# A five-stage transformer kernel: experts, second attention and last layer in one block, with operands loaded ahead

## The chip, the cores and the metric

The kernel runs on one core of a Trainium2 chip. The metric is the device time of one execution in microseconds, as the median of several runs. The core has a matmul engine (TensorE, PE in the rows), VectorE (DVE), ScalarE (ACT), GpSimd (POOL) and SyncE (SP), which here only issues DMA transfers; each runs its own instruction stream and meets the others at semaphores. Matmuls read from the on-chip memory SBUF and write to the accumulator memory PSUM.

## What is computed

`x` is 16 batches of 512 tokens with 512 features. All of it is float32, and every layer adds its gated result to `x`:

```python
x = x + tanh(g_xattn[0]) * cross_attention(layernorm(x), ctx, Wq, Wkv, Wo, ...)   # 16 heads
x = x + tanh(g_ffn[0])   * experts(layernorm(x), Wg, bg, We, be)                  # one of 8 experts for each token
x = x + tanh(g_xattn[1]) * one_head_attention(layernorm(x), ctx, ctx, L1_Wq, L1_bq)
x = x + tanh(g_ffn[1])   * quantized_linear(layernorm(x), weight, bias)
```

The experts are `relu(x @ We[e] + be[e]) * p` with the expert `e` that the gate chooses. The last layer rounds its input to 255 steps whose size is `max(abs(input)) / 127` over all 8192 tokens, so that it can't begin before the whole of the layer ahead is done; its weights are -1, 0 or 1.

## The kernel before

The program is a row of stages, each a Python function that opens a block of its own (`nc.Block()`), into which it writes the streams of the five engines:

- `constants` and `prepare` (to about 210 us): the weights are split into high and low parts, and the keys and values of both attentions are made and stored to device memory (`fold_keys`, `v1_pairs`).
- `attend_and_route` (to about 1008 us): first attention and gate; each token's row is scattered to `routed`, sorted by expert.
- `run_experts` (L1366 to L1553): 71 tiles of 128 sorted tokens. SyncE loads a tile `x[k]` and its bias row into one of 8 buffers, 7 tiles ahead; ScalarE normalizes, TensorE turns the tile (L1535) and multiplies it with the expert's weights in three passes (L120 to L122), VectorE and ScalarE add the bias, clip and mix. VectorE measures the new row, GpSimd makes the scale and the offset of the next norm out of it, and then scatters the rows by an indirect DMA (L1429) to `results`, in the tokens' order. Most of the 71 tiles run in a loop of 8 tiles.
- `attend_context` (L1561 to L1846): the second attention, 16 batches of 4 tiles. SyncE loads a batch `x3` (1028 KB), its keys and its values. GpSimd normalizes the tiles into `xn` (L1648), TensorE turns them (L1688), ScalarE and VectorE copy them out of PSUM, TensorE makes the scores (L1697). The softmax and the product with the values follow. For the last layer ScalarE squares the rows, VectorE takes the largest square (L1801), GpSimd makes `istd3` (L1661) and `offset3` (L1664).
- `quantized_layer` (L1849 to L1969): VectorE reduces the largest ratio of all tokens in four small steps (L1899 to L1905), TensorE turns it over (L1948), VectorE reduces (L1907), GpSimd takes the root (L1889), VectorE makes the step sizes, scales and offsets (L1909 to L1918). Then 32 pairs of tiles go through ScalarE (L1967), TensorE (turn L1944), VectorE (round L1924), TensorE (L1957), VectorE (L1934) and out.

A stage ends in this way. A function of the block waits where a transfer must have landed:

```python
            for k in range(BUFFERS):
                pool.wait_ge(stored[k], 16 * len(range(k, SLOTS, BUFFERS)))
```

then every engine passes the block's end, where it drains and meets the others, and then, for `run_experts` among others, the callback of `Memory` clears the stage's semaphores and lets all engines meet a second time (L52 to L54):

```python
        self.nc.clear_and_free_semaphores(self.sems)
        self.nc.all_engine_barrier()
```

`attend_context` begins with its callback for the same (L1605). The 8 expert weights lie in the `slots` at the top of SBUF until `run_experts` is over; `x3` is allocated once they are given up. The order of the transfers is that in which SyncE's stream is written; nothing reorders it. Of the lines in the rows, L54 is the line of the second meeting, L1369 is the end of the block of `run_experts`, L1564 that of `attend_context`.

Of the kernel before, what the change touches and what calls it, by code (L numbers as in the profile page):

```python
# [5 lines left out]
F32 = mybir.dt.float32  # L6
# [8 lines left out]
P = 128  # L15
# [41 lines left out]
def wait(eng, sem, n):  # L57

    if not isinstance(n, int) or n > 0:
        eng.wait_ge(sem, n)  # L60
# [1305 lines left out]
def run_experts(nc, t, consts, keep, experts):  # L1366


    with ExitStack() as ctx:  # L1369
# [26 lines left out]
        ctx.callback(mem.clear_semaphores)  # L1396
        block = ctx.enter_context(nc.Block())
# [13 lines left out]
        def _(pool):  # L1411
            pool.iota(pad_row[:], [[P, SLOTS]], base=0, channel_multiplier=1).then_inc(zeros_made, 1)
# [20 lines left out]
            for k in range(BUFFERS):  # L1433
                pool.wait_ge(stored[k], 16 * len(range(k, SLOTS, BUFFERS)))
# [119 lines left out]


# [5 lines left out]
def attend_context(nc, t, consts, keep, x3):  # L1561


    with ExitStack() as ctx:  # L1564
        mem = Memory(nc, ctx, "context_")
        BANKS = 3
        minus_half = mem.sbuf("minus_half", [P, TILES])
        xn = mem.sbuf("xn", [P, TILES, D])
        x_t = mem.sbuf("x_t", [P, CHUNKS, SEQ])
        keys = mem.sbuf("keys", [P, 2, CHUNKS, KEYS])  # L1570
        key_bias = keep["key_bias"]
        values = mem.sbuf("values", [P, 2, 2, D], F32R)
# [15 lines left out]
            "filled", "xn_ready", "turned", "copied_act", "copied_dve", "scored", "scores_ready", "scores_turned",  # L1588
# [4 lines left out]
        keys_loaded, values_loaded = [[mem.sem(f"{n}{k}") for k in range(2)] for n in ("keys_loaded", "values_loaded")]  # L1593
# [11 lines left out]
        ctx.callback(mem.clear_semaphores)  # L1605
        block = ctx.enter_context(nc.Block())

        @block.sync
        def _(sp):
            def load_x(b):  # L1610

                wait(sp, x_loaded[b % AHEAD], 16 * (b // AHEAD))
# [29 lines left out]
        def _(pool):  # L1642
            def normalize(b, tiles=range(TILES)):
                pool.wait_ge(x_loaded[b % AHEAD], 16 * (b // AHEAD + 1))
                for i in tiles:
                    n = TILES * b + i
                    wait(pool, S["turned"], n - TILES + 1)
# [19 lines left out]
            pool.memset(minus_half[:], -0.5).then_inc(S["filled"], 1)  # L1667
            normalize(0)
            normalize(1)
            pool.wait_ge(S["filled"], 1)  # L1670
# [9 lines left out]
            pool.wait_ge(S["offset3_made"], BATCHES)  # L1680
# [166 lines left out]


def quantized_layer(nc, t, consts, keep, x3):  # L1849


    with ExitStack() as ctx:
# [3 lines left out]
        bias_row = mem.sbuf("bias_row", [P, D])  # L1856
        top, largest, unit, per_unit, gain, half = [mem.sbuf(n, [P, 1]) for n in (
            "top", "largest", "unit", "per_unit", "gain", "half")]
# [6 lines left out]
        S = {n: mem.sem(n) for n in ("row_loaded", "row_scaled", "filled", "rated", "spread_out", "tops_turned", "reduced", "step", "scaled", "turned", "rounded",  # L1865
# [5 lines left out]
        block = ctx.enter_context(nc.Block())  # L1871

        @block.sync
        def _(sp):
            sp.dma_start(bias_row[:], t["L1_ffn_bias"].partition_broadcast(P)).then_inc(S["row_loaded"], 16)
# [8 lines left out]
        def _(pool):  # L1884
            pool.memset(half[:], 0.5).then_inc(S["filled"], 1)
            pool.wait_ge(S["filled"], 1)
# [11 lines left out]
        def _(dve):  # L1898
            dve.tensor_tensor(ratio[:], keep["largest"][:], keep["istd3"][:], ALU.mult).then_inc(S["rated"], 1)  # L1899
# [8 lines left out]
            dve.wait_ge(S["row_loaded"], 16)  # L1908
            dve.tensor_scalar(bias_row[:], bias_row[:], consts["gates"][:, 3:4], None, ALU.mult).then_inc(S["row_scaled"], 1)  # L1909
# [52 lines left out]
        def _(act):  # L1962
            act.wait_ge(S["step"], 5)
# [8 lines left out]
def flamingo(nc, t):  # L1972
    with ExitStack() as ctx:
# [8 lines left out]
        with ExitStack() as first:  # L1982
# [4 lines left out]
            start = first_batch(early, slots)  # L1987
            prepare(nc, hold, t, consts, keep, slots, start)
            attend_and_route(nc, hold, t, consts, keep, slots, experts, start)
            run_experts(nc, t, consts, keep, experts)  # L1990
        x3 = mem.sbuf("x3", [P, BATCHES * TILES, RESULT])
        attend_context(nc, t, consts, keep, x3)
        quantized_layer(nc, t, consts, keep, x3)
# [23 lines left out]
```

## Time and profile before

| what | value |
|---|---|
| median of 3 runs | 1540.11 us (1538.57 to 1540.85) |
| the profiled execution | 1542.0 us |
| its span, first to last instruction | 1540.2 us |
| mean granted TensorE clock | 0.959 of full speed |
| TensorE busy | 1418.4 us, 92% of the span |
| VectorE, ScalarE, GpSimd busy | 1059.5, 776.3, 673.7 us |
| moved by DMA | 213.40 MB, 139 GB/s on average |

All times of rows are microseconds from the span's start. The times of the runs are some 1.8 us above a span, since they hold what lies around it. A granted clock of 0.50 is 1.2 GHz and of 1.00 is 2.4 GHz.

### The profile page before, as it was taken

The page shows a single profiled execution, that of the slowest core. Times are in us where ns is not written, and L with a number is a line of the kernel's source. Part 1 is how long each engine was busy: PE and PEld are TensorE (multiplying, and loading weights), DVE is VectorE, ACT ScalarE, POOL GpSimd, SP SyncE. Part 2 cuts the span into 40 slices and gives each one's busy share as a digit, 9 for nine tenths or more (in the row PEclk, how much of TensorE's full clock was granted, in tenths as well). Part 3 has the DMA queues.
Part 4 walks back from the last instruction along what each step waited for, and adds up shares of the span by engine and source line. Part 5 has one row for each costly group of instructions (what it writes and reads, how often), then busy time and mean ns, then how long its engine had stood idle before and what let it go on. Part 6 is the DMA issues. An engine that isn't in the chain of part 4 may idle for free. (4 is left out here: it accounts for less than half of the span.)

```text
span 1540.2 us, 26313 instructions
## 1 busy us (share of the span) xinstructions
PE 1418.4 (92%) x7479; PEld 1045.0 (68%) x7490; DVE 1059.5 (69%) x2166; ACT 776.3 (50%) x1711; POOL 673.7 (44%) x1063
## 2 busy tenths in 40 slices
PE   7999978999999999999999998469999956999598
PEld 6888855777777777777777775358877744766365
DVE  5586745666667666677666675658878852899698
ACT  3321124555556555556555554535555532777554
POOL 0022232454343554333454332626666653554486
PEclk9999988999999999999999998779999987999799
DMA  6889860112111212111212104558777747664055
GB/s 204 237 281 306 277 197 20 46 70 75 52 41 64 74 67 74 58 45 51 74 67 74 66 14 137 203 162 238 233 232 236 229 144 233 209 193 113 35 205 205
DMA packets 105732, 213.40 MB, mean 139 GB/s; under 512 B 9728, under 2 KB 24064, under 8 KB 105664
## 3 DMA queue, kind: packets, MB, share of 16 engines
q1 hardware_dynamic: 94864, 176.96, 37.0%
q0 software_dynamic: 10800, 35.60, 5.9%
q8 instruction: 34, 0.56, 0.1%
q14 instruction: 34, 0.28, 0.1%
HBM read 132.34 MB, written 80.19 MB: 138 GB/s over the span
## 5 line engine op out<-in xcount | busy, mean ns | idle before, releaser
L945 ACT ACTIVATE attend_weights<-attend_score,attend_shift 120x512 f32<-120x512 f32 x256 | 172.8, 693 | 68.9 <-DVE attend_shift L1076 68.9
L1314 POOL TENSOR_SCALAR attend_minus_mean<-attend_row_sum 128x1 f32<-128x1 f32 x64 | 16.2, 253 | 340.4 <-DVE attend_x L1161 340.3
L1076 DVE TENSOR_REDUCE attend_shift<-attend_score 120x4 f32<-120x2048 f32 x64 | 146.0, 2282 | 2.9 <-PE attend_score L821 2.9
L1048 DVE TENSOR_TENSOR attend_x_t_lo<-attend_turns,attend_x_t_hi 128x512 fp32r<-128x512 f32 x128 | 86.7, 687 | 74.2 <-ACT attend_x_t_hi L927 74.2
L927 ACT ACTIVATE attend_x_t_hi<-attend_turns 128x512 fp32r<-128x512 f32 x128 | 74.7, 600 | 97.6 <-PE attend_turns L784 97.5
L120 PE MATMUL experts_sums<-expert_w,experts_x_t_lo 128*128 x284 | 119.3, 420 | 0.3 <-DVE experts_x_t_lo L1469 0.3
L122 PE MATMUL experts_sums<-expert_w,experts_x_t_hi 128*128 x284 | 112.7, 397 | 0.0
L121 PE MATMUL experts_sums<-expert_w,experts_x_t_hi 128*128 x284 | 112.6, 397 | 0.0
L120 PE MATMUL attend_sums<-wo_hi,attend_out_t_lo 128*128 128x512 f32 x256 | 103.9, 406 | 5.5 <-DVE attend_out_t_lo L1069 5.2
L120 PE MATMUL attend_sums<-attend_x_t_hi,wq_lo 128*128 128x512 f32 x256 | 106.6, 417 | 1.4 <-DVE attend_x_t_lo L1048 1.4
L120 PE MATMUL attend_sums<-wg_hi,attend_x_t_lo 128*128 128x512 f32 x256 | 106.3, 415 | 0.8 <-DVE attend_x_t_lo L1048 0.8
L1429 POOL DMA_INDIRECT results<-experts_x,experts_to x71 | 80.4, 1132 | 56.4 <-DVE experts_moments L1480 31.9
L121 PE MATMUL attend_sums<-wg_lo,attend_x_t_hi 128*128 128x512 f32 x256 | 101.7, 397 | 0.0
L122 PE MATMUL attend_sums<-wg_hi,attend_x_t_hi 128*128 128x512 f32 x256 | 101.6, 397 | 0.0
L122 PE MATMUL attend_sums<-attend_x_t_hi,wq_hi 128*128 128x512 f32 x256 | 101.6, 397 | 0.0
L121 PE MATMUL attend_sums<-attend_x_t_lo,wq_hi 128*128 128x512 f32 x256 | 101.5, 396 | 0.0
L122 PE MATMUL attend_sums<-wo_hi,attend_out_t_hi 128*128 128x512 f32 x256 | 100.8, 394 | 0.0
L121 PE MATMUL attend_sums<-wo_lo,attend_out_t_hi 128*128 128x512 f32 x256 | 100.7, 393 | 0.0
L1161 DVE SCALAR_TENSOR_TENSOR attend_x<-attend_sums,gates,attend_x 128x512 f32<-128x512 f32 x64 | 48.0, 750 | 72.3 <-PE attend_sums L122 71.7
L1525 ACT ACTIVATE experts_inner<-experts_inner 128x512 f32<-128x512 f32 x71 | 44.9, 632 | 99.1 <-DVE experts_inner L1491 99.1
L784 PEld LDWEIGHTS attend_turns<-ident,attend_xn 128*128 128x128 f32 x512 | 61.0, 144 | 40.7 <-issue 14.8
L784 PE MATMUL attend_turns<-ident,attend_xn 128*128 128x128 f32 x512 | 76.0, 283 | 12.7 <-POOL attend_xn L1328 5.3
(281 smaller groups left out, 3936.7 us busy)
## 6 DMA issues: line engine op xcount, KB each, us to landing
experts_x<-routed SPq DMA_DIRECT2D x71, 258.0 KB, 3.6
experts_bias<-in_L_ffn_be SPq DMA_DIRECT2D x71, 256.0 KB, 4.1
x<-results SPq DMA_DIRECT2D x16, 1028.0 KB, 7.7
attend_x<-in_x SPq DMA_DIRECT2D x16, 1024.0 KB, 5.6
out_x<-x SPq DMA_DIRECT2D x32, 512.0 KB, 2.8
raw<-in_x SPq DMA_DIRECT2D x8, 1024.0 KB, 8.4
prepare_raw<-in_x SPq DMA_DIRECT2D x8, 1024.0 KB, 8.5
expert_raw<-in_L_ffn_We SPq DMA_DIRECT2D x8, 1024.0 KB, 7.5
```

Of the source, the lines that this page charges most:

```text
L120: pe.matmul(out, left_lo, right_hi, start=first, stop=False)
L121: pe.matmul(out, left_hi, right_lo, start=False, stop=False)
L122: return pe.matmul(out, left_hi, right_hi, start=False, stop=last)
L784: last = pe.transpose(turns[:, bank, c, :], source[:, c * P:(c + 1) * P], consts["ident"][:])
L927: act.activation(out, turns[:, bank], ACT.Copy).then_inc(S[done], 1)
L945: act.activation(weights[0:KEYS, m % 2, g, :], score[0:KEYS, g, :], ACT.Exp, bias=shift[0:KEYS, m % 2, g:g + 1], accum_out=total[0:KEYS, m ...
L1048: dve.tensor_tensor(lo, turns[:, bank], hi.bitcast(F32), ALU.subtract).then_inc(S["turn_done"], 1)
L1076: dve.tensor_reduce(shift[0:KEYS, m % 2, :], score[0:KEYS], AX_X, ALU.max, negate=True).then_inc(S["shifted"], 1)
L1161: dve.scalar_tensor_tensor(x1[:, odd, i, 0:D], sums[:, bank, :], consts["gates"][:, 0:1], x[odd][:, i, :], ALU.mult, ALU.add, accum_out=ro ...
L1314: pool.tensor_scalar(minus_mean1[:, i:i + 1], row_sum1[:, i:i + 1], -1.0 / D, None, ALU.mult).then_inc(S["mean1_made"], 1)
L1429: pool.indirect_dma_start(t["results"], bass.IndirectOffsetOnAxis(ap=to[:, k:k + 1], axis=0), x[k][:, 0:RESULT], None).then_inc(stored[k], 16)
L1525: act.activation(inner[k % 2][:], inner[k % 2][:], ACT.Relu).then_inc(clipped, 1)
```

## The change

The three last stages share one block, opened in `flamingo`. The two meetings between `run_experts` and `attend_context`, the clearing of their semaphores, and the two meetings between `attend_context` and `quantized_layer` are gone; what has to be kept in order is kept by waits on single semaphores. SyncE, not GpSimd, waits for the 71 scatters. The tiles for keys, values, the last layer's bias row and two constants have SBUF of their own from the start of `run_experts`, so that the first two keys and values and the bias row are loaded while the experts run; `x3` is placed over the experts' weights. The first batch of `x3` comes in four transfers of one tile with a semaphore each, the others in one as before. In the last layer the scales and offsets are made ahead of the scaled bias row and `gain`, and ScalarE waits for the first two alone. Buffers that belonged to the first batch of `attend_and_route` are given back before `run_experts`, so that buffers of the experts lie at other addresses.

```diff
+def later_state(nc, mem):
+    S = {n: mem.sem("later_" + n) for n in ("row_loaded", "filled")}
+    S["keys_loaded"], S["values_loaded"] = [[mem.sem(f"later_{n}{k}") for k in range(2)] for n in ("keys_loaded", "values_loaded")]
+    return {"keys": mem.sbuf("context_keys", [P, 2, CHUNKS, KEYS]), "values": mem.sbuf("context_values", [P, 2, 2, D], F32R),
+            "bias_row": mem.sbuf("quantized_bias_row", [P, D]), "minus_half": mem.sbuf("minus_half", [P, TILES]),
+            "half": mem.sbuf("half", [P, 1]), "sems": S,
+            "x3": nc.alloc_sbuf_tensor_at("x3", [P, BATCHES * TILES, RESULT], F32,
+                                          offset=Slots.TOP - BATCHES * TILES * RESULT * 4)}
...
-def run_experts(nc, t, consts, keep, experts):
+def run_experts(nc, block, t, consts, keep, experts, later):
...
-        ctx.callback(mem.clear_semaphores)
-        block = ctx.enter_context(nc.Block())
...
         def _(pool):
+            pool.memset(later["minus_half"][:], -0.5).then_inc(later["sems"]["filled"], 1)
+            pool.memset(later["half"][:], 0.5).then_inc(later["sems"]["filled"], 1)
...
-            for k in range(BUFFERS):
-                pool.wait_ge(stored[k], 16 * len(range(k, SLOTS, BUFFERS)))
...
+        return [(stored[k], 16 * len(range(k, SLOTS, BUFFERS))) for k in range(BUFFERS)]
...
-            load_x(0)
             load_keys(0)
-            load_x(1)
             load_keys(1)
             load_values(0)
+            load_values(1)
+            sp.dma_start(later["bias_row"][:], t["L1_ffn_bias"].partition_broadcast(P)).then_inc(later["sems"]["row_loaded"], 16)
+            for done, n in stored:
+                sp.wait_ge(done, n)
+            for i in range(TILES):
+                sp.dma_start(x3[:, i, :], t["results"][RESULTS_AT + P * i:RESULTS_AT + P * (i + 1), :]).then_inc(first_loaded[i], 16)
+            load_x(1)
             load_x(2)
-            load_values(1)
             load_x(3)
...
             def normalize(b, tiles=range(TILES)):
-                pool.wait_ge(x_loaded[b % AHEAD], 16 * (b // AHEAD + 1))
+                if b > 0:
+                    pool.wait_ge(x_loaded[b % AHEAD], 16 * x_loads(b))
                 for i in tiles:
                     n = TILES * b + i
+                    if b == 0:
+                        pool.wait_ge(first_loaded[i], 16)
                     wait(pool, S["turned"], n - TILES + 1)
...
-            pool.wait_ge(S["offset3_made"], BATCHES)
...
         def _(dve):
+            dve.wait_ge(attended["istd3_made"], BATCHES)
+            dve.wait_ge(attended["largest_made"], COUNT)
             dve.tensor_tensor(ratio[:], keep["largest"][:], keep["istd3"][:], ALU.mult).then_inc(S["rated"], 1)
...
-            dve.wait_ge(S["row_loaded"], 16)
-            dve.tensor_scalar(bias_row[:], bias_row[:], consts["gates"][:, 3:4], None, ALU.mult).then_inc(S["row_scaled"], 1)
...
             dve.reciprocal(per_unit[:], unit[:]).then_inc(S["step"], 1)
+            dve.wait_ge(S["step"], 2)
+            dve.wait_ge(attended["offset3_made"], BATCHES)
+            dve.tensor_scalar(scale[:], keep["istd3"][:], per_unit[:], None, ALU.mult).then_inc(S["step"], 1)
+            dve.tensor_scalar(offset[:], keep["offset3"][:], per_unit[:], None, ALU.mult).then_inc(S["step"], 1)
+            dve.wait_ge(later["sems"]["row_loaded"], 16)
+            dve.tensor_scalar(bias_row[:], bias_row[:], consts["gates"][:, 3:4], None, ALU.mult).then_inc(S["row_scaled"], 1)
             dve.tensor_scalar(gain[:], unit[:], keep["w_scale"][:], consts["gates"][:, 3:4], ALU.mult, ALU.mult
                               ).then_inc(S["step"], 1)
-            dve.wait_ge(S["step"], 3)
-            dve.tensor_scalar(scale[:], keep["istd3"][:], per_unit[:], None, ALU.mult).then_inc(S["step"], 1)
-            dve.tensor_scalar(offset[:], keep["offset3"][:], per_unit[:], None, ALU.mult).then_inc(S["step"], 1)
             dve.wait_ge(S["step"], 5)
...
         def _(act):
-            act.wait_ge(S["step"], 5)
+            act.wait_ge(S["step"], 4)
...
+            later = later_state(nc, early)
+            block = first.enter_context(nc.Block())
+            stored = run_experts(nc, block, t, consts, keep, experts, later)
+            S = attend_context(nc, block, t, consts, keep, later, stored)
+            quantized_layer(nc, block, t, consts, keep, later, S)
```

The instructions move in two places. The first is SyncE's stream, from its last transfer for the experts on; a row is a DMA transfer with its destination and source, and the branches are the ends of blocks. Before:

```order
L1447 DMA experts_bias<-in_L_ffn_be 128x512
L1404 REGISTER_ALU
L1404 COMPARE_AND_BRANCH
L1369 UNCONDITIONAL_BRANCH
L1608 UNCONDITIONAL_BRANCH
L1613 DMA x<-results 128x4x514
L1618 DMA context_keys<-fold_keys 128x480
L1613 DMA x<-results 128x4x514
L1618 DMA context_keys<-fold_keys 128x480
L1623 DMA context_values<-v_pairs 120x1024
L1613 DMA x<-results 128x4x514
L1623 DMA context_values<-v_pairs 120x1024
```

and in the changed kernel:

```order
L1457 DMA experts_bias<-in_L_ffn_be 128x512
L1414 REGISTER_ALU
L1414 COMPARE_AND_BRANCH
L1620 UNCONDITIONAL_BRANCH
L1629 DMA context_keys<-fold_keys 128x480 x2
L1634 DMA context_values<-v_pairs 120x1024 x2
L1640 DMA quantized_bias_row<-in_L_ffn_bias 128x512
L1644 DMA x_6918<-results 128x514 x4
L1624 DMA x_6918<-results 128x4x514 x4
```

Five transfers stand ahead of the first batch of `x3` (`x_6918` is its name here), which is now four rows of 128x514.

The second place is VectorE at the start of the last layer, from the reduced maximum on. Before:

```order
L1907 TENSOR_REDUCE quantized_top<-quantized_sums 128x1
L1909 TENSOR_SCALAR quantized_bias_row<-quantized_bias_row,gates 128x512
L1911 TENSOR_SCALAR quantized_unit<-quantized_largest 128x1
L1913 RECIPROCAL quantized_per_unit<-quantized_unit 128x1
L1914 TENSOR_SCALAR quantized_gain<-quantized_unit,w_scale,gates 128x1
L1917 TENSOR_SCALAR quantized_scale<-istd,quantized_per_unit 128x64
L1918 TENSOR_SCALAR quantized_offset<-offset,quantized_per_unit 128x64
```

and in the changed kernel:

```order
L1921 TENSOR_REDUCE quantized_top<-quantized_sums 128x1
L1923 TENSOR_SCALAR quantized_unit<-quantized_largest 128x1
L1925 RECIPROCAL quantized_per_unit<-quantized_unit 128x1
L1928 TENSOR_SCALAR quantized_scale<-istd,quantized_per_unit 128x64
L1929 TENSOR_SCALAR quantized_offset<-offset,quantized_per_unit 128x64
L1931 TENSOR_SCALAR quantized_bias_row<-quantized_bias_row,gates 128x512
L1932 TENSOR_SCALAR quantized_gain<-quantized_unit,w_scale,gates 128x1
```

The bias row and `gain` moved from ahead of scale and offset to behind them.

## Rows read from the trace of the kernel before

**Rows 1.** The page, part 1: busy time of each engine, share of the span, instructions.

```profile
PE 1418.4 (92%) x7479; PEld 1045.0 (68%) x7490; DVE 1059.5 (69%) x2166; ACT 776.3 (50%) x1711; POOL 673.7 (44%) x1063
```

**Rows 2.** Windows: PE, PEld, DVE, ACT, POOL busy (instructions), granted clock, DMA share, GB/s.

```profile
1015.00:1259.00 244.00, 237.26 (x1132) 189.52 (x1132) 193.77 (x425) 131.76 (x212) 153.07 (x277) 0.99 0.76 223
1259.00:1281.08 22.08, 0.01 (x1) 0.01 (x1) 0.18 (x1) 0.00 (x0) 5.00 (x10) 0.52 0.33 111
...
1302.00:1430.00 128.00, 126.30 (x624) 86.63 (x623) 114.40 (x260) 93.66 (x285) 60.62 (x105) 1.00 0.55 162
1449.74:1537.00 87.26, 85.12 (x502) 55.61 (x512) 77.49 (x64) 46.94 (x62) 69.80 (x32) 0.97 0.48 185
```

**Rows 3.** Timeline of TensorE: start, duration, engine, line, what [idle before <- releaser].

```profile
1254.65 0.40 PE L122 MATMUL experts_sums<-expert_w,experts_x_t_hi 128*128 x1
1281.08 3.93 PE L1688 MATMUL context_turns<-ident,context_xn 128*128 128x128 f32 x16 [26.02 <-POOL context_xn L1648]
1285.83 5.99 PE L1697 MATMUL context_score_bank<-context_x_t,context_keys 128*120 128x512 f32 x8 [0.83 <-issue]
```

**Rows 4.** Timeline of GpSimd around the end of the experts.

```profile
1263.95 1.09 POOL L1429 DMA_INDIRECT results<-experts_x,experts_to  x1 [0.77 <-POOL experts_x L1425]
1274.88 0.10 POOL L1667 MEMSET context_minus_half<- 128x4 f32 x1 [9.84 <-POOLq L54]
1280.26 3.02 POOL L1648 TENSOR_SCALAR context_xn<-x 128x512 f32<-128x512 f32 x4 [5.28 <-DMA x<-results]
```

**Rows 5.** DMA issues from 1263.9 to 1266: count and us to landing.

```profile
results<-experts_x,experts_to POOLq DMA_INDIRECT x1, 3.8
```

**Rows 6.** Line L1369, the end of the experts' block: duration ns min/median/max, start.

```profile
L1369 POOLq COMPARE_BRANCH  x1: 38/38/38, 1267.9 to 1267.9; - x1
L1369 POOLq DRAIN  x1: 5868/5868/5868, 1268.1 to 1268.1; - x1
```

**Rows 7.** Timeline of SyncE's queue at the same place.

```profile
1245.33 0.33 SPq L1447 DMA_DIRECT2D experts_bias<-in_L_ffn_be  x1
...
1274.87 0.39 SPq L1613 DMA_DIRECT2D x<-results  x1
```

**Rows 8.** DMA issues from 1263 to 1275.5: KB each, us to landing.

```profile
x<-results SPq DMA_DIRECT2D x1, 1028.0 KB, 5.3
```

**Rows 9.** Line L1443, 71 loads of 258 KB for the experts: from issue to landing.

```profile
DMA to landing us min/median/max: 2.6/3.6/5.3
```

**Rows 10.** Window while the first batches of `x` arrive: as rows 2.

```profile
1279.00:1280.00 1.00, 0.00 (x0) 0.00 (x0) 0.00 (x0) 0.00 (x0) 0.00 (x0) 0.50 1.05 389
```

**Rows 11.** Windows of TensorE alone: busy, granted clock, DMA share, GB/s.

```profile
1290.50:1291.00 0.50, 0.50 (x2) 0.97 1.00 230
...
1454.00:1454.50 0.50, 0.50 (x3) 0.63 0.00 0
```

**Rows 12.** Timeline of GpSimd within the experts' loop.

```profile
1241.13 1.09 POOL L1429 DMA_INDIRECT results<-experts_x,experts_to  x1 [0.80 <-issue]
1242.29 0.23 POOL L1421 TENSOR_SCALAR experts_spread<-experts_moments 128x1 f32<-128x1 f32 x1
```

**Rows 13.** Timelines of GpSimd, VectorE and ScalarE at the start of the last layer.

```profile
1440.54 1.01 POOL L1661 TENSOR_TENSOR istd<-context_spread,context_minus_half 128x4 f32<-128x4 f32 x1
...
1444.94 0.55 POOL L1889 TENSOR_TENSOR quantized_largest<-quantized_top,quantized_half 128x1 f32<-128x1 f32 x1 [1.95 <-DVE quantized_top L1907]
...
1442.93 0.23 DVE L1899 TENSOR_TENSOR quantized_ratio<-largest,istd 128x64 f32<-128x64 f32 x1 [2.03 <-PEq L54]
...
1446.76 0.48 DVE L1909 TENSOR_SCALAR quantized_bias_row<-quantized_bias_row,gates 128x512 f32<-128x512 f32 x1 [1.98 <-DMA quantized_bias_row<-in_L_ffn_bias]
1447.16 0.15 DVE L1911 TENSOR_SCALAR quantized_unit<-quantized_largest 128x1 f32<-128x1 f32 x1
...
1447.42 0.25 DVE L1914 TENSOR_SCALAR quantized_gain<-quantized_unit,w_scale,gates 128x1 f32<-128x1 f32 x1
...
1448.17 2.93 ACT L1967 ACTIVATE quantized_scaled<-x,quantized_offset,quantized_scale 128x512 f32<-128x512 f32 x4 [7.99 <-DVE quantized_offset L1918]
```

More of the change, by code:

```diff
@@ L1553, in _, with attend_context @@
             tiles_in_turn(pe, tile)
+        return [(stored[k], 16 * len(range(k, SLOTS, BUFFERS))) for k in range(BUFFERS)]
 WEIGHT_COUNT = float(D * D)
 ROUNDER = 1.5 * 2 ** 23
-def attend_context(nc, t, consts, keep, x3):
+def attend_context(nc, block, t, consts, keep, later, stored):
     with ExitStack() as ctx:
@@ L1566, in attend_context @@
         BANKS = 3
-        minus_half = mem.sbuf("minus_half", [P, TILES])
+        x3, keys, values, minus_half = [later[n] for n in ("x3", "keys", "values", "minus_half")]
         xn = mem.sbuf("xn", [P, TILES, D])
         x_t = mem.sbuf("x_t", [P, CHUNKS, SEQ])
-        keys = mem.sbuf("keys", [P, 2, CHUNKS, KEYS])
         key_bias = keep["key_bias"]
-        values = mem.sbuf("values", [P, 2, 2, D], F32R)
         scores = mem.sbuf("scores", [P, SEQ])
@@ L1592, in attend_context @@
         x_loaded = [mem.sem(f"x_loaded{k}") for k in range(AHEAD)]
-        keys_loaded, values_loaded = [[mem.sem(f"{n}{k}") for k in range(2)] for n in ("keys_loaded", "values_loaded")]
+        first_loaded = [mem.sem(f"first_loaded{i}") for i in range(TILES)]
+        keys_loaded, values_loaded = later["sems"]["keys_loaded"], later["sems"]["values_loaded"]
         def row(n):
@@ L1603, in batch, with x_loads @@
             return slice(TILES * b, TILES * (b + 1))
-        ctx.callback(mem.clear_semaphores)
-        block = ctx.enter_context(nc.Block())
+        def x_loads(b):
+            return b // AHEAD + (b % AHEAD > 0)
         @block.sync
@@ L1610, in load_x @@
             def load_x(b):
-                wait(sp, x_loaded[b % AHEAD], 16 * (b // AHEAD))
+                wait(sp, x_loaded[b % AHEAD], 16 * (x_loads(b) - 1))
                 sp.dma_start(x3[:, batch(b), :], t["results"][RESULTS_AT + SEQ * b:RESULTS_AT + SEQ * (b + 1), :].rearrange(
@@ L1665, in scale_of @@
                                    ALU.mult).then_inc(S["offset3_made"], 1)
-            pool.memset(minus_half[:], -0.5).then_inc(S["filled"], 1)
             normalize(0)
             normalize(1)
-            pool.wait_ge(S["filled"], 1)
+            pool.wait_ge(later["sems"]["filled"], 2)
             for j in range(BATCHES + 2):
@@ L1846, in _, with quantized_layer @@
                     largest_of(TILES * (j - 2) + 3)
-def quantized_layer(nc, t, consts, keep, x3):
+        return S
+def quantized_layer(nc, block, t, consts, keep, later, attended):
     with ExitStack() as ctx:
@@ L1855, in quantized_layer @@
         PAIRS = COUNT // 2
-        bias_row = mem.sbuf("bias_row", [P, D])
-        top, largest, unit, per_unit, gain, half = [mem.sbuf(n, [P, 1]) for n in (
-            "top", "largest", "unit", "per_unit", "gain", "half")]
+        x3, bias_row, half = later["x3"], later["bias_row"], later["half"]
+        top, largest, unit, per_unit, gain = [mem.sbuf(n, [P, 1]) for n in ("top", "largest", "unit", "per_unit", "gain")]
         ratio, top_wide = mem.sbuf("ratio", [P, COUNT]), mem.sbuf("top_wide", [P, P])
@@ L1864, in quantized_layer @@
         sums = mem.psum("sums", [P, 2, 2, D])
-        S = {n: mem.sem(n) for n in ("row_loaded", "row_scaled", "filled", "rated", "spread_out", "tops_turned", "reduced", "step", "scaled", "turned", "rounded",
+        S = {n: mem.sem(n) for n in ("row_scaled", "rated", "spread_out", "tops_turned", "reduced", "step", "scaled", "turned", "rounded",
                                      "summed", "biased", "mixed", "stored")}
@@ L1869, in rows @@
             return x3[:, 2 * n:2 * n + 2, 0:D]
-        block = ctx.enter_context(nc.Block())
         @block.sync
         def _(sp):
-            sp.dma_start(bias_row[:], t["L1_ffn_bias"].partition_broadcast(P)).then_inc(S["row_loaded"], 16)
             out = t["out"].rearrange("b (i p) d -> p (b i) d", p=P)
@@ L1884, in _ @@
         def _(pool):
-            pool.memset(half[:], 0.5).then_inc(S["filled"], 1)
-            pool.wait_ge(S["filled"], 1)
             pool.wait_ge(S["reduced"], 1)
@@ L1986, in flamingo @@
             experts = expert_state(early, slots)
[L1987 to L1993, printed above, removed]
+            with ExitStack() as begun:
+                start = first_batch(Memory(nc, begun), slots)
+                prepare(nc, hold, t, consts, keep, slots, start)
+                attend_and_route(nc, hold, t, consts, keep, slots, experts, start)
+            later = later_state(nc, early)
[3 more added lines that the diff above has]
+            quantized_layer(nc, block, t, consts, keep, later, S)
 _INS = ['x', 'ctx_1024', 'g_xattn', 'g_ffn', 'L0_xattn_Wq', 'L0_xattn_bq', 'L0_xattn_Wkv', 'L0_xattn_bkv',
```

2 lines of the change are left out of this document (1 added, 1 removed).

## The prediction, written before the changed kernel had run

> **What bounds the kernel now.** I read the page's busy shares first: TensorE is busy for 92% of the span [rows 1], so that only the rest, and the places where it runs at a low clock, can be had without taking work off it. The windows by stage show where those places are [rows 2]. In the experts TensorE is busy for 237.3 of 244 us and in the steady part of the second attention for 126.3 of 128 us, at full clock. Between the two it does nothing for 22 us and more, at a granted clock of 0.52. The change removes no matmul; it works on this gap and on the one ahead of the last layer.
>
> The timeline of TensorE bounds the first gap: the last product of the experts starts at 1254.65 and the first turn of the second attention at 1281.08, released by GpSimd's `xn` [rows 3]. GpSimd's own timeline [rows 4] says what the gap is made of. Up to 1265.04 GpSimd handles the last tiles: measure, scale, offset, scatter. This tail is work that the change leaves as it is. Its last scatter is issued at 1263.95 and lands 3.8 us later [rows 5], at 1267.75, which agrees with the branch behind GpSimd's wait at 1267.9 [rows 6]. From there to the first transfer of `x` at 1274.87 [rows 7] nothing of the computation goes on. The end of the block has one large entry, a drain of GpSimd of 5.87 us from 1268.1; the second meeting and the clearing of semaphores take the remaining 0.9 us. The first batch then lands at 1280.26, and 0.82 us later TensorE starts.
>
> **First term: the meetings between the experts and the second attention.** Afterwards SyncE itself waits for the scatters and issues the first tile at once, at about 1267.9 instead of 1274.87: **7.0 us**. From both sides: it can't be earlier than the landing at 1267.75 (7.1), and if something of the drain stays in the way it is the 0.9 us behind it alone.
>
> The eight waits in SyncE's stream have behind them only transfers that need `results`. The five transfers put ahead of the waits go out from 1245.7 on [rows 7], 22 us before they could hold anything up. They carry 2 x 240, 2 x 480 and 256 KB, 1.7 MB; at the 389 GB/s of [rows 10] that is 4.4 us of traffic, over before 1251. The experts' last load and last bias row stand ahead of them in the same queue, and the scatters that share the DMA engines with them are 16 us ahead of the one that counts. I cost them at nothing; without this cover they could cost up to 4.4 us. Two fills of 0.1 us that GpSimd now does first of all in the experts lie ahead of a long wait for the first measured tile: nothing.
>
> **Second term: the first batch in four transfers.** Before, the whole batch of 1028 KB lands 5.39 us after its issue [rows 4, 7, 8]. For one tile of 257 KB the nearest rows are the 71 loads of 258 KB, 2.6 us at the least, 3.6 in the median, 5.3 at the most [rows 9]. Most of those shared the engines with bias rows and scatters, while here nothing else moves, so I take 3.0: **2.4 us**, with 2.8 and 0.1 as ends. The later tiles don't take it back. TensorE needs 3.93 us for four turns at the low clock, about 0.98 each [rows 3], so tile 3 is wanted by TensorE some 6.8 us after the first issue and by GpSimd at 6.0, when the 1028 KB that took 5.4 us as one transfer are in. The three more issues of about 0.4 us each fall into this time. The second batch is now behind them, but also no longer behind keys; 2 MB at 389 GB/s are 5.3 us, so it lands some 7 to 8 us after the first issue, and TensorE wants it only behind the scores of the first batch, 5.99 us of work that begins 8.5 us after it.
>
> The Trainium skill's page "DMA: Bandwidth & Descriptors", in "Anatomy of one DMA", speaks against small transfers: about 2.0 us fixed for each and the bytes at 436 GB/s, half of the rate lost at 860 KB. By it the first tile lands after 2.6 us and the whole batch after 4.4, so the estimate of this term is 1.8 us and of the sum 11.9; the trace has 5.4 for the whole batch.
>
> From TensorE's start on, the second attention keeps its order and its durations, and moves ahead as one piece by 9.4 us.
>
> **Third term: the start of the last layer.** VectorE begins at 1442.93, held by the meeting (PEq L54), though the last value that it uses, `istd`, is done at 1440.54 + 1.01 = 1441.55 [rows 13]. With a plain wait it begins at about 1441.65: 1.28 us. The small steps up to the root move with it, so the root ends at 1444.21 instead of 1445.49. Before, VectorE then waits until 1446.76 for the bias row, which was requested only at the block's start, scales it for 0.48 us, and gets to `unit` at 1447.16. Now `unit` comes 0.07 us after the root, at 1444.28. From `unit` to ScalarE's first piece it was 1.01 us, of which `gain` was 0.25; 0.76 remain, and ScalarE starts at 1445.04 instead of 1448.17: **3.1 us**. The floor, if the meeting was free, is 1.85. Bias row and `gain` now run 0.7 us behind ScalarE's start; GpSimd needs the row after two pieces of ScalarE (1.5 us), VectorE itself is wanted again only when the first turn is done, 3.7 us later. Both are covered; without the cover it would be 0.7 us.
>
> The 87 us of pairs behind it are TensorE's, busy for 85.1 of 87.3 us [rows 2], and stay.
>
> **Sum:** 7.0 + 2.4 + 3.1 = 12.5 us. Against the profiled execution's 1542.0 this gives 1529.5; against the median of the runs, 1.9 us lower, 1527.6, which I predict.
>
> **The clock.** TensorE falls to 1.2 GHz in both gaps, before and after. It is at full clock again 9.4 us after its first turn in the second attention, and 4.5 us after the first turn in the last layer [rows 3, 11]. I let both stretches move with the work. If the first took as little as the second, 4.9 us less would run at half speed: 2.5 us more gain. I take the same 2.5 us for the other side.
>
> **The rivals.**
>
> - **GpSimd isn't free.** The drain lasted until 1273.97, 8.9 us past the end of the last scatter's instruction. Perhaps GpSimd is at work in that time, and would hold `xn` until then, wherever the wait stands. Then `xn` starts at 1274.0 and not at 1270.9; 9.4 us shrink to 6.3, and the sum to 9.4: 1530.7. Against it: within the loop GpSimd begins an arithmetic instruction at 1242.29, 0.07 us after a scatter's instruction has ended [rows 12]. This rival follows a rule of the Trainium skill, "PSUM — Partial Sum Buffer", "Engine vs sequencer instructions": a drain waits for the engine to go fully idle. Chance 0.12.
> - **The four transfers gain nothing.** Each has its own issue and completion, and the first lands at the 5.3 us of the slowest row. 12.5 - 2.3 = 10.2 us: 1529.9. Chance 0.05.
> - **The preloads and the new addresses slow the experts: the other side.** Place: the loop of 71 tiles, 244 us, whose buffers lie elsewhere now and whose streams stand in a longer block. It is a chain through five engines, 3.4 us a tile, and each 0.1 us in it costs 7.1 us. From 0.18 us a tile on (5%) the gain is gone; at 0.3 us the sum is +21.3 - 12.5 = 8.8 us slower, 1548.9. For it speaks only that such chains are sensitive; against it, that no instruction of the loop is changed, added or moved. Chance 0.03.
> - **It doesn't do what it says.** The meetings are gone in the streams, but another wait takes their place, such as the scatters' eight semaphores reaching SyncE late, or the clock rising late in both stages: the gain falls below 3.1 us, 1538.5. Chance 0.03.
>
> **How the numbers follow.** The forecast has 0.77. Its own range is 1527.6 with 2.5 us for the clock and the first tile's ends; downwards these reach 1524.7. Upwards the first two rivals give 1530.7, and with a microsecond for the runs' own spread (1538.57 to 1540.85) 1532.0. So 1524.5 to 1532.0, which leaves out the last two rivals and the tails. A measurement of this kernel tells about 0.2% or 3.1 us from no change. The first three cases are beyond it on the fast side: faster 0.94, no change 0.03, slower 0.03.
>
> **What would show it.** In the profile afterwards: SyncE issues the first tile 0.2 us behind the last scatter's landing; `xn` starts 3.0 us later and the first turn 0.8 us after that, so that TensorE's gap is 17 us instead of 26. VectorE starts the last layer 0.1 us after the last `istd`, and ScalarE 3.4 us after VectorE instead of 5.2. The windows of the experts and of the steady attention stay at 244 and at 8 us a batch. I am wrong if `xn` waits with its tile landed, if the experts' tiles take longer, or if more than 10 us at low clock follow the first turn.

## The result and the profile after

The changed kernel takes **1527.58 us** in the median of 4 runs (1527.06 to 1527.92), the kernel before 1540.48 in the same measurement (4 runs, 1538.57 to 1542.62): ratio 0.9914, with a 95% interval of 0.9900 to 0.9929. That is 12.9 us less, where 12.5 were predicted. The profiled execution took 1527.49 us, its span 1524.9, its mean granted clock 0.964.

The page of the changed kernel, busy time of each engine, answers to [rows 1]: each engine's busy time is within 0.4% of what it was, and the span has changed.

```profile
PE 1416.7 (93%) x7489; PEld 1043.7 (68%) x7490; DVE 1062.7 (70%) x2166; ACT 776.4 (51%) x1711; POOL 672.3 (44%) x1063
```

Windows of the changed kernel, columns as in [rows 2]: the experts, the gap, the steady part of the second attention, the pairs of the last layer. The last two rows answer to the first of [rows 11]: between them TensorE's clock rises in the second attention.

```profile
1012.90:1256.90 244.00, 234.89 (x1132) 188.12 (x1132) 195.96 (x425) 131.74 (x212) 152.74 (x278) 0.99 0.82 230
1256.90:1269.37 12.47, 0.00 (x0) 0.00 (x0) 0.31 (x3) 0.00 (x0) 4.72 (x9) 0.54 0.38 121
1289.90:1417.90 128.00, 126.31 (x624) 86.85 (x624) 114.53 (x259) 93.34 (x284) 60.59 (x105) 1.00 0.54 162
1434.64:1521.90 87.26, 85.61 (x512) 55.53 (x512) 77.40 (x64) 46.97 (x62) 69.69 (x32) 0.98 0.48 186
1278.00:1278.50 0.50, 0.50 (x2) 0.20 (x1) 0.00 (x0) 0.00 (x0) 0.00 (x0) 0.56 1.05 391
1278.50:1279.00 0.50, 0.50 (x2) 0.18 (x1) 0.00 (x0) 0.00 (x0) 0.00 (x0) 1.00 1.04 382
```

Timelines of TensorE, GpSimd and SyncE's queue between the experts and the second attention, for [rows 3, 4, 7], and then the four transfers of line 1644, as in [rows 9]:

```profile
1253.61 0.40 PE L134 MATMUL experts_sums<-expert_w,experts_x_t_hi 128*128 x1
1269.37 4.14 PE L1704 MATMUL context_turns<-ident,context_xn 128*128 128x128 f32 x16 [15.37 <-POOL context_xn L1666]
...
1261.68 1.08 POOL L1441 DMA_INDIRECT results<-experts_x,experts_to  x1 [0.77 <-POOL experts_x L1437]
1268.56 1.56 POOL L1666 TENSOR_SCALAR context_xn<-x 128x512 f32<-128x512 f32 x2 [5.80 <-DMA x<-results]
1270.54 0.77 POOL L1666 TENSOR_SCALAR context_xn<-x 128x512 f32<-128x512 f32 x1 [0.41 <-DMA x<-results]
...
1245.89 0.62 SPq L1640 DMA_DIRECT2D quantized_bias_row<-in_L_ffn_bias  x1
1265.78 1.76 SPq L1644 DMA_DIRECT2D x<-results  x4
...
DMA to landing us min/median/max: 2.7/3.5/4.4
```

The start of the last layer, for [rows 13]:

```profile
1428.67 1.01 POOL L1679 TENSOR_TENSOR istd<-context_spread,minus_half 128x4 f32<-128x4 f32 x1
...
1429.71 0.23 DVE L1913 TENSOR_TENSOR quantized_ratio<-largest,istd 128x64 f32<-128x64 f32 x1 [0.68 <-POOL istd L1679]
...
1432.23 0.15 DVE L1923 TENSOR_SCALAR quantized_unit<-quantized_largest 128x1 f32<-128x1 f32 x1 [0.66 <-POOL quantized_largest L1901]
...
1432.95 0.48 DVE L1931 TENSOR_SCALAR quantized_bias_row<-quantized_bias_row,gates 128x512 f32<-128x512 f32 x1
...
1433.07 2.93 ACT L1982 ACTIVATE quantized_scaled<-x,quantized_offset,quantized_scale 128x512 f32<-128x512 f32 x4 [4.76 <-DVE quantized_offset L1929]
```

Laid piece by piece beside the profile of before, in us (each piece is a difference of two starts or ends in the timelines; the experts' first load stands at 1009.20 before and 1007.13 after):

| piece | before | after | difference |
|---|---|---|---|
| start to the experts' first load | 1009.20 | 1007.13 | -2.1 |
| to the end of the last scatter's instruction | 255.84 | 255.63 | -0.2 |
| to the request of the first `x` | 9.83 | 3.02 | **-6.8** |
| to the first `xn` | 5.39 | 2.78 | **-2.6** |
| to the end of the last `istd` | 161.29 | 161.12 | -0.2 |
| to ScalarE's first piece of the last layer | 6.62 | 3.39 | **-3.2** |
| to the end | 92.0 | 91.8 | -0.2 |

The three pieces that the change touches gave 12.6 us. No instruction ahead of the first row's end was changed, so I take its 2.1 us for drift between two executions. In the profiles of all thirteen versions run here the experts' first load stands between 1003.7 and 1009.2. For that reason the experiments below are read by pieces, and their medians only as a second witness.

### The profile page after: what moved, and what is told of

Same layout as the page of the kernel before. It is cut to its first block and busy times, and to the rows that moved or that the text cites. A ratio compares the mean times of both kernels' runs of the same rounds, so it can differ in the third digit from the quotient of the medians.

```text
span 1524.9 us, 26277 instructions
## 1 busy us (share of the span) xinstructions
PE 1416.7 (93%) x7489; PEld 1043.7 (68%) x7490; DVE 1062.7 (70%) x2166; ACT 776.4 (51%) x1711; POOL 672.3 (44%) x1063
## 5 line engine op out<-in xcount | busy, mean ns | idle before, releaser
L796 PEld LDWEIGHTS attend_turns<-ident,attend_xn 128*128 128x128 f32 x512 | 61.0, 144 | 41.3 <-issue 15.4
```

What stands on the lines that cost most here:

```text
L796: last = pe.transpose(turns[:, bank, c, :], source[:, c * P:(c + 1) * P], consts["ident"][:])
```

## The experiments

Each is the changed kernel with the edit shown, profiled, and most of them timed against the kernel before on the same chip.

**The changed kernel once more.**

> The changed kernel once more, as the base for the runs beside it. Expected 1527.5 us, with the first tile of x requested 3.0 us after the last scatter's instruction ends, xn 2.8 us later, and the last layer's first piece of ScalarE 3.4 us after the last istd.

Measured: 1526.69 us (1525.07 to 1529.99), ratio 0.9918 (0.9888 to 0.9948). From scatter to request 2.9 us, to `xn` 2.9, from the last `istd` to ScalarE 3.39. One piece differs: from the first turn to the last `istd` it takes 157.6 us, not 160.3. The timeline of TensorE in this repetition shows why:

```profile
1270.19 3.49 PE L1704 MATMUL context_turns<-ident,context_xn 128*128 128x128 f32 x16 [15.59 <-POOL context_xn L1666]
1274.51 3.67 PE L1713 MATMUL context_score_bank<-context_x_t,context_keys 128*120 128x512 f32 x8 [0.83 <-ACT context_x_t L1769]
```

The first scores take 3.67 us instead of 5.69, since the granted clock is already up 2.9 to 3.3 us after the first turn and not only after 9. Window of this repetition, columns as in [rows 2]:

```profile
1273.00:1273.50 0.50, 0.50 (x5) 0.44 (x4) 0.00 (x0) 0.29 (x1) 0.00 (x0) 0.91 1.02 395
```

The same kernel thus has both cases.

**The meeting back, GpSimd waits for the scatters; and the same with SyncE waiting.** Only one meeting comes back; the second one and the clearing of semaphores stay out. These two kernels separate the drain from the rest of the first term.

```diff
-    block = first.enter_context(nc.Block())
-    stored = run_experts(nc, block, t, consts, keep, experts, later)
+    with nc.Block() as block:
+        stored = run_experts(nc, block, t, consts, keep, experts, later)
+    block = first.enter_context(nc.Block())
...
     tiles_in_turn(pool, tile)
+    for k in range(BUFFERS):
+        pool.wait_ge(stored[k], 16 * len(range(k, SLOTS, BUFFERS)))
```

In the second kernel the same eight waits are SyncE's instead, in its experts' stream. In both, keys, values and bias row are requested at the end of that stream.

> One meeting put back between experts and second attention, with GpSimd waiting for the scatters ahead of it as in the kernel before; no second meeting, no clearing, operands loaded ahead, x in four transfers. My theory (the meeting is the 7.0 us, and the drain of GpSimd is 5.9 of them): x is requested 9.1 us after the end of the last scatter's instruction instead of 3.0, time +6.1 us, 1533.6. Rival (the second meeting and the clearing of semaphores were the cost): less than +2 us, below 1529.5.

> The same meeting, but SyncE waits for the scatters, so that GpSimd comes to its drain as soon as the last scatter's instruction is over. If the drain is a time of its own of 5.9 us, it runs beside the scatters' 2.9 us and x is requested 6.2 us after the instruction's end: +3.2 us, 1530.7. If GpSimd has hidden work that ends 8.9 us after the last scatter's instruction wherever the drain stands, x is requested at 9.1 us as in the run with GpSimd's wait, the drain is about 8.9 us long: +6.1 us, 1533.6.

Measured: 1534.07 us (ratio 0.9966, 0.9952 to 0.9980) and 1531.50 (0.9943, 0.9925 to 0.9960). The request comes 9.21 us behind the end of the last scatter's instruction with GpSimd waiting, 6.13 with SyncE, and 3.02 with no meeting: 6.2 us for the one meeting. In the kernel before, with the second meeting and the clearing, it was 9.83, 0.6 us more. Line 2007, the meeting, in the one kernel and then in the other (name, duration in ns, start):

```profile
L2007 POOLq COMPARE_BRANCH  x1: 37/37/37, 1264.8 to 1264.8; - x1
L2007 POOLq DRAIN  x1: 5868/5868/5868, 1264.9 to 1264.9; - x1
```

```profile
L2007 POOLq DRAIN  x1: 7202/7202/7202, 1261.9 to 1261.9; - x1
```

In the second kernel the drain stands directly behind the last scatter's instruction, which ends at 1263.21, and is over at 1269.1, 5.9 us later. So it runs beside the landing if GpSimd doesn't first wait for that: half of the first term (3.1 us) was the order "wait for the landing, then drain", half the drain itself.

**Does GpSimd do anything in this time?** As with SyncE waiting, with one small fill behind the last scatter:

```diff
     tiles_in_turn(pool, tile)
+    pool.memset(half[:], -0.5)
```

> As the run with the meeting and SyncE's wait, with one fill of a 128x1 tile on GpSimd between the last scatter and the drain. If the 5.9 us are the drain's own whenever a scatter's instruction stands right ahead of it, the drain is now some 0.04 us long, the meeting ends with SyncE's wait, and x is requested 3.3 us after the scatter's instruction instead of 6.1. If the drain waits for something that the scatter leaves behind, it stays until 5.9 us after the scatter's instruction, fill or not, and x is requested at 6.1 us.

```profile
1262.96 1.09 POOL L1441 DMA_INDIRECT results<-experts_x,experts_to  x1 [0.77 <-POOL experts_x L1437]
1264.06 0.11 POOL L1445 MEMSET experts_half<- 128x1 f32 x1
```

```profile
L2008 POOLq DRAIN  x1: 7298/7298/7298, 1262.8 to 1262.8; - x1
```

Measured in one run: 1529.44 us. The request comes 6.25 us behind the scatter's instruction, so that the fill doesn't make the drain short. The fill itself runs 0.01 us behind the scatter's instruction. GpSimd is free for it, and the rival "GpSimd isn't free" has its direct answer. The drain still ends at 1270.1, 5.9 us behind the fill. The Trainium skill's page "PSUM — Partial Sum Buffer", "Engine vs sequencer instructions", has a drain wait for the engine to be fully idle. The trace agrees in so far as the drain doesn't end ahead of GpSimd's last instruction. It ends 5.9 us behind it, and the trace doesn't show what it waits for in this time.

**One transfer for the first batch.**

```diff
-    for i in range(TILES):
-        sp.dma_start(x3[:, i, :], t["results"][RESULTS_AT + P * i:RESULTS_AT + P * (i + 1), :]).then_inc(first_loaded[i], 16)
+    sp.dma_start(x3[:, batch(0), :], t["results"][RESULTS_AT:RESULTS_AT + SEQ, :].rearrange("(i p) d -> p i d", p=P)
+                         ).then_inc(first_loaded[0], 16)
...
-                        pool.wait_ge(first_loaded[i], 16)
+                        pool.wait_ge(first_loaded[0], 16)
```

> The changed kernel with the first batch of x in one transfer of 1028 KB. My theory: it lands 5.4 us after its issue instead of 2.8, nothing else hides the difference: +2.5 us, 1530.1. Rival (TensorE's four turns at the low clock set the end of the first batch either way, and the later tiles take the gain back): under +0.7 us. From the page's fit of the skill, 1.8 us.

Measured: 1530.14 us, ratio 0.9936 (0.9915 to 0.9957). `xn` starts 5.60 us behind the request, against 2.78 and 2.90 in the two profiles of the changed kernel: 2.7 to 2.8 us. In this execution the clock rose early, as in the repetition. Beside that one, the later tiles take nothing back: from the first `xn` to the last `istd` it is 158.49 us here and 158.42 there. So the second term is shown. For the one transfer, line 1643:

```profile
DMA to landing us min/median/max: 5.5/5.5/5.5
```

**The meeting ahead of the last layer back.** Only `quantized_layer` gets a block of its own again; the experts and the second attention stay in one.

> The changed kernel with one meeting put back ahead of the last layer; bias row loaded ahead and order of the small steps as changed. My theory: VectorE starts 0.7 to 1.3 us after the last istd instead of 0.03, nothing else: +1.0 us. The kernel before had 1.38 us with its two meetings. Rival (the meeting is hidden behind the last squares and maxima): 0.

Measured: 1536.28 us (10 runs, 1530.98 to 1541.95), ratio 0.9971 (0.9952 to 0.9989), 8.7 us above the changed kernel's 1527.58, where +1.0 was expected. **My theory fell.** The profile shows 6.5 us of it at the meeting; the remaining 2 us lie within the spread of these runs. From the last `istd` to VectorE it is not the 1.4 us of the kernel before but 6.53, and the reason is again the drain:

```profile
1436.90 0.23 DVE L1913 TENSOR_TENSOR quantized_ratio<-largest,istd 128x64 f32<-128x64 f32 x1 [7.18 <-PEq L2007]
```

```profile
L2007 POOLq DRAIN  x1: 6133/6133/6133, 1430.4 to 1430.4; - x1
```

The last scatter was 165 us in the past, and GpSimd had computed ever since. In the kernel before, the drain at this place (line 1564) and that at the end of the kernel (line 1852; it includes 2.2 us of GpSimd's last sum) were short:

```profile
L1564 POOLq DRAIN  x1: 40/40/40, 1442.0 to 1442.0; - x1
...
L1852 POOLq DRAIN  x1: 2289/2289/2289, 1528.3 to 1528.3; - x1
```

The changed kernel has its long one at the end, on line 1997. It ends at 1521.2, 5.9 us beyond the last sum of GpSimd, which is over at 1515.3:

```profile
L1997 POOLq DRAIN  x1: 8118/8118/8118, 1513.1 to 1513.1; - x1
```

New theory: the first drain of GpSimd behind a series of scatters costs 5.3 us (first attention) or 5.9 us (experts) beyond GpSimd's last instruction, wherever it stands; the next is short. (Of the 6133 ns above, some 0.3 us are the rest of the last `offset`, which ends at 1430.65.) The two kernels with the first meeting back bear it out: 2284 and 2286 ns on line 1997. So does the end of the block ahead of the first attention, which has no scatter, here in the changed kernel: the drain lasts 5980 ns, but GpSimd's last four sums run until 204.70, and the drain ends within 0.1 us of them.

```profile
198.72 5.98 POOL L410 TENSOR_TENSOR attend_x<-attend_x,attend_bo_row 128x512 f32<-128x512 f32 x4
...
L150 POOLq DRAIN  x1: 5980/5980/5980, 198.8 to 198.8; - x1
```

A rival is thereby answered, that the end of any long block costs GpSimd a long drain. The record shows one thing more. Behind the 64 scatters of the first attention the drain lasts 5298 ns, behind the 71 of the experts 5868: 82.8 and 82.6 ns for each scatter. This suggests a price for each indirect transfer since the last drain. No run changes the number of scatters alone, so it isn't shown.

**That theory put to the test.** As the last kernel, with a drain written out behind the experts' last scatter:

```diff
     tiles_in_turn(pool, tile)
+    pool.drain()
```

> The changed kernel with the meeting ahead of the last layer put back (as in e6_meet_last), and one drain of GpSimd written out behind its last scatter of the experts. If the first drain after the scatters costs GpSimd some 5.9 us whenever it comes and the next is short: the written drain ends about 5.9 us behind the end of the last scatter's instruction, beside the landing and the load of x, so that xn starts within 0.4 us of where it did; the meeting ahead of the last layer then holds VectorE for 0.7 to 1.4 us after the last istd (6.53 in e6_meet_last, 1.38 before), with a drain of GpSimd of about 0.04 us there. Span about 5 us under that of e6_meet_last, the drift of the unchanged parts (some us) aside. If instead the drain at a meeting costs GpSimd 6 us each time that it has to go to the end of a long block, VectorE is again held for about 6.5 us and the span stays where it was.

Measured in one run: 1527.21 us, span 1525.4. The written drain (line 1445) ends at 1269.2, 5.9 us behind the scatter's instruction. `xn` starts at 1269.32, directly behind it and 3.1 us behind the request instead of 2.8. So the drain runs almost wholly beside the landing and the load, and at the meeting ahead of the last layer GpSimd's drain is short. VectorE starts 0.70 us after the last `istd`:

```profile
L1445 POOLq DRAIN  x1: 7202/7202/7202, 1262.0 to 1262.0; - x1
...
L2008 POOLq DRAIN  x1: 301/301/301, 1430.0 to 1430.0; - x1
...
1430.70 0.23 DVE L1914 TENSOR_TENSOR quantized_ratio<-largest,istd 128x64 f32<-128x64 f32 x1 [1.35 <-PEq L2008]
```

The first 0.28 of the 301 ns are the rest of `offset`, which ends at 1430.28. One line takes 5.8 us off the meeting.

**The start of the last layer: row late, order old, both.** The bias row requested only after the last `istd`, as before; the old order of VectorE's steps (bias row first of all, `gain` ahead of `scale`, and ScalarE waits for all five steps). The edit for the late row:

```diff
-    sp.dma_start(later["bias_row"][:], t["L1_ffn_bias"].partition_broadcast(P)).then_inc(later["sems"]["row_loaded"], 16)
...
+    sp.wait_ge(attended["istd3_made"], BATCHES)
+    sp.dma_start(later["bias_row"][:], t["L1_ffn_bias"].partition_broadcast(P)).then_inc(later["sems"]["row_loaded"], 16)
     out = t["out"].rearrange("b (i p) d -> p (b i) d", p=P)
```

> The changed kernel with the bias row requested only when the last istd is made, and the bias row and gain made ahead of scale and offset, as before; no meeting. My theory: the row lands 3.9 us after the last istd, unit comes 0.4 us later, and ScalarE's first piece 1.0 us after that, 5.3 us after the last istd instead of 3.4: +1.9 us.

> The bias row requested when the last istd is made, but scale and offset made ahead of it as in the change. My theory: the new order alone hides the transfer, since the row lands 3.9 us after the last istd and is wanted by GpSimd only behind ScalarE's first two pieces: ScalarE's first piece 3.4 us after the last istd as in the change, first row added by GpSimd no later: 0 to +0.2 us. Rival (the load ahead is what gains): +1.9 us as in the run beside it.

> The changed kernel with the bias row loaded ahead, but scaled, and gain made, ahead of scale and offset, as before. With the row there, VectorE scales it while GpSimd takes the root (0.66 us of VectorE waiting against 0.48), so only gain's 0.25 us is left on the path: ScalarE's first piece 3.6 us after the last istd, +0.25 us.

From the last `istd` to ScalarE's first piece: 4.68 us with both, 3.39 with the late row alone, 3.73 with the old order alone, 3.39 in the changed kernel. In the same order the times are 1529.65 us (median of 6, ratio 0.9932, 0.9912 to 0.9953), and 1526.28 and 1528.83 (one run each). The new order alone hides the row wholly, so that the early load adds nothing to it; the early load alone leaves 0.34 us, with `gain` back on the path. The size with both is 1.29 us, under the 1.9 expected, since the row landed 3.2 us after its request here and 3.9 us in the kernel before. VectorE's wait for it:

```profile
1429.29 0.49 DVE L1924 TENSOR_SCALAR quantized_bias_row<-quantized_bias_row,gates 128x512 f32<-128x512 f32 x1 [1.39 <-DMA quantized_bias_row<-in_L_ffn_bias]
```

**Keys and values behind the first batch.** SyncE's loads ahead of its waits moved behind the four tiles, keys and values in the order of before, the bias row behind them.

> The changed kernel with the first keys, values and the bias row requested behind the first batch of x, as in the kernel before. My theory: the first keys land long before TensorE's scores, which begin 8.6 us after the first request of x; the load ahead of keys and values gains nothing: 0 us, the first tile of x still lands 2.8 us after its request. Rival (the loads ahead free the queue for x): +0.5 to +2 us.

Measured: 1528.57 us (1524.97 to 1531.27), ratio 0.9936 (0.9914 to 0.9957). `xn` 2.76 us behind the request, the first score 5.06 behind the first turn (4.98), and from the first turn to the last `istd` it takes 160.4 us (160.3). Loading them ahead gains nothing.

**The same wait elsewhere.** Ahead of the experts, GpSimd of the first attention waits for its 64 scatters and is drained after that. SyncE takes the wait:

```diff
     iterations(pool, iteration)
-    pool.wait_ge(S["scattered"], 16 * TILES * BATCHES)
...
     iterations(sp, iteration)
+    sp.wait_ge(S["scattered"], 16 * TILES * BATCHES)
```

> The changed kernel with one more change, which the drain rows point to: at the end of the first attention SyncE and not GpSimd waits for the last scatters, so that GpSimd's drain runs beside their landing. My theory: the drain of 5.3 us starts at the scatter's instruction's end and not 2.9 us later; the meeting then waits for VectorE's and SyncE's last work, 2.5 us earlier: -2.5 us, 1525 us. Rival (the drain there waits for the landing): 0.

Line 626, that meeting, in the changed kernel and then here:

```profile
L626 POOLq COMPARE_BRANCH  x1: 41/41/41, 1000.0 to 1000.0; - x1
L626 POOLq DRAIN  x1: 5298/5298/5298, 1000.2 to 1000.2; - x1
```

```profile
L626 POOLq DRAIN  x1: 11069/11069/11069, 991.2 to 991.2; - x1
L626 SPq COMPARE_BRANCH  x1: 41/41/41, 1002.4 to 1002.4; - x1
L626 DVEq DRAIN  x1: 7743/7743/7743, 995.0 to 995.0; - x1
```

From the end of the last scatter's instruction to the experts' first load it is 7.5 us, against 9.4 to 10.4, in the mean 9.8, in the other thirteen profiles. The last scatter's instruction ends at 996.94, the drain at 1002.27; VectorE's drain ends at 1002.74 and is the next limit. The median is 1524.10 us of 6 runs (1520.87 to 1528.14), the lowest span of all, 1521.1. The ratio, 0.9913 (0.9892 to 0.9935), is that of the changed kernel. The piece shows the 2.3 us; the runs' medians, with a spread of 7 us, don't settle it.

## Why the prediction was right, and where it was not

**The meetings (7.0 predicted, 6.8 in the profile).** SyncE requests the first tile at 1265.78, 0.1 us behind the landing of the last scatter. Putting one meeting back returns 6.2 us of the 6.8. The 0.6 left over go, by the difference of the two kernels, to the second meeting and the clearing; no run puts these back alone. What failed is what I thought of the drain. I took it for a price paid at this meeting and gone with it, and asked only whether something of it stays in the way. It isn't gone: it moved to the end of the kernel, where it ends at 1521.2 beside the last sums and the last output, 3.7 us before the end of the span. There it costs nothing. Where it had met another meeting, as ahead of the last layer, the change would have given back 5 us of its 7. That the total came out in spite of this is luck: the end of the kernel had room for the drain, and nothing in my working looked there.

**The first tile (2.4 predicted, 2.6).** The tile lands in 2.7 us, not 3.0. I had the later tiles in time. In fact tiles 3 and 4 made GpSimd wait 0.41 and 0.27 us, and the first score begins 4.98 us behind the first turn instead of 4.75: 0.2 us later. By the last `istd` nothing of this is left (160.31 us from the first turn, and 160.47 before). The estimate from the Trainium skill's page "DMA: Bandwidth & Descriptors", "Anatomy of one DMA — SWDGE (gpsimd) path", was 1.8 us. That fit is for transfers that GpSimd issues, and these are SyncE's. Its 2.6 us for one tile are near the measured 2.7, but its 4.4 for the batch are not the 5.5 that one transfer took here, and the measured difference is 2.7 to 2.8.

**The last layer (3.1 predicted, 3.2).** VectorE starts 0.03 us after the last `istd` and ScalarE 3.36 after VectorE. The split of the term was half right. With late row and old order 1.29 us come back, where my working had 1.85 for row and order, and 0.34 with the old order alone. The 1.28 us for the meeting (1.35 measured) hold only when both places lose their meetings: they are the price of a meeting whose drain has been paid earlier. Of this change, removing only the first meeting would have made the second one dearer by 5 us, which no step of mine foresaw.

**The clock.** In the profile of the change it rises 9.1 us after the first turn, as before (9.4), so it has no part in the difference of these two. In the repetition it is up 2.9 us after the turn. I had allowed 2.5 us for this, and it is worth 2.7 (160.3 against 157.6 us from the first turn to the last `istd`). Of the fourteen profiles five have the early rise, 2.9 to 4.0 us after the first turn, and nine the late one, 8.1 to 9.6, by the granted clock in their rows. The length of TensorE's gap doesn't decide it: 15.6 to 19.2 us ahead of the early ones, 15.4 to 26.0 ahead of the late. What does stays open.

**What I left out.** 2.1 us of the difference between the two profiles lie ahead of every changed instruction. TensorE's gap is 15.4 us and not the 17 that I gave as a sign, since from the start of TensorE's last product to the end of the last scatter's instruction it took 9.2 us where it had taken 10.4. This is drift too: the experiments leave that part as it is, and it takes 9.2 to 9.4 us in three of their profiles and 10.3 to 10.4 in nine. My sum was made on one execution, and the time of the experts' first load alone varies by over 5 us; the median difference of 12.9 us agrees with 12.5 better than that allows one to expect. **The rivals:** GpSimd was free, the four transfers did gain, and the experts' piece took 255.6 us where it had taken 255.8. In the twelve other profiles it takes 254.9 to 257.4 us, so the feared 0.18 us a tile, 12.5 us in all, is excluded; a slowing of a microsecond would not be seen.

## What to carry to other kernels

Where a meeting of the engines costs microseconds, look for the one drain that pays, and at which later meeting it will be paid once this one is gone. If GpSimd has written with indirect transfers, let another engine wait for them, and let GpSimd be drained while they land; a drain written out there takes the price off a later meeting. A first load that everything waits for is worth splitting so that its first part alone releases the chain. Compare profiles by pieces that begin at a common event, since the parts nobody touched drift.

## What was not expected of the hardware

GpSimd's first drain after indirect transfers ends 5.3 us (first attention, 64 scatters) or 5.9 us (experts, 71) behind GpSimd's last instruction, whatever that is. It takes as long when the last scatter was 165 us ago and GpSimd had computed since. A second drain without such transfers in between takes 0.04 us. Arithmetic of GpSimd isn't held: a fill ran 0.01 us behind a scatter's instruction. What is being waited for isn't in the trace.

The granted clock rises between 2.9 and 9.6 us after the same first turn in different executions, behind gaps of TensorE of 15 to 26 us, and differently in two executions of one kernel. The early rise occurred with and without a meeting of the engines ahead of the turns.
